# A two-layer transformer on one core: outputs between the two halves of a key projection, and transposed scores of two heads at a time in the last two steps of the second attention

## The diff under test

In `go_on` of the first attention TensorE makes the sums of squares between the two halves of projection 2, the output tiles 0 and 1 ahead of projection 3, the transposes of the shares between its halves, and tiles 2 and 3 behind it, ahead of the transposes of the logits. VectorE follows in that order, with the sum of tile 3 as its last piece. The product of the squared row sums and the epsilon goes from VectorE to GpSimd, as two operations. Behind the last batch, VectorE and GpSimd take the routing of the batch before it among the sums and ahead of the normalisation. In the last two steps of the second attention, TensorE takes fills in pairs, tile by tile in turn (two heads on two groups of rows), and the fills go over banks 0 to 5 instead of 3 to 5.

```diff
@@ -192,6 +192,7 @@
         square = diffT[:, 0, 0:PAIRS, :]
         attnT = sb("attnT", [P, PAIRS, T])
         eps_sum = sb("eps_sum", [P, UN])
+        eps_all = sb("eps_all", [P, UN])
         mean_sq = sb("mean_sq", [P, UN])
         rms = sb("rms", [P, UN])
         z = sb("z", [P, QT, D])
@@ -236,7 +237,7 @@
 
             sp.sem_inc(s.share_stored, 16)
             load_x(1)
-            sp.wait_ge(s.consts_set, 5)
+            sp.wait_ge(s.consts_set, 6)
             for b in range(B):
                 sp.dma_start(share_dram[E0 * REPS0:, b * T:b * T + T], diff[0:share_dram.shape[0] - E0 * REPS0, 1, :])\
                     .then_inc(s.ones_stored, 16)
@@ -411,20 +412,21 @@
             def go_on(b, logits, shares):
 
                 pe.wait_ge(s.exp_done, 2 * UN * (b + 1))
-                for half in range(2):
-                    project(b + 1, 2, half, 2 + half)
+                project(b + 1, 2, 0, 2)
                 square_sums(b)
-                pe.wait_ge(s.diffT_copied, UN * (b + 1))
+                project(b + 1, 2, 1, 3)
                 if logits:
+                    pe.wait_ge(s.diffT_copied, UN * (b + 1))
                     logits_forth(b - 1)
+                outputs(b, (0, 1))
+                pe.wait_ge(s.proj_read, 8 * (b + 1) + 4)
+                project(b + 1, 3, 0, 0)
                 if shares:
                     shares_forth(b - 2)
-                pe.wait_ge(s.proj_read, 8 * (b + 1) + 4)
-                for half in range(2):
-                    project(b + 1, 3, half, half)
+                project(b + 1, 3, 1, 1)
+                outputs(b, (2, 3))
                 if logits:
                     logits_back(b - 1)
-                outputs(b, range(QT))
                 first_scores(b + 1)
 
             for j in range(4):
@@ -598,10 +600,11 @@
             nc.vector.memset(nb.power[:], -0.5).then_inc(s.consts_set, 1)
             nc.vector.memset(nb.eps[:], EPS).then_inc(s.consts_set, 1)
             nc.vector.memset(power[:], -0.5).then_inc(s.consts_set, 1)
+            nc.vector.memset(eps_all[:], EPS).then_inc(s.consts_set, 1)
             nc.vector.memset(diff[:, 1, :], 1.0).then_inc(s.consts_set, 1)
             nc.vector.memset(behind[:], 1.0).then_inc(s.consts_set, 1)
             nc.vector.memset(ahead_of[:], 0.0).then_inc(s.consts_set, 1)
-            dve.wait_ge(s.consts_set, 7)
+            dve.wait_ge(s.consts_set, 8)
             for g in range(1, GROUPS):
                 nc.vector.memset(ahead_of[:, g, 0:g], 1.0).then_inc(s.consts_set, 1)
                 nc.vector.memset(behind[:, g, 0:g], 0.0).then_inc(s.consts_set, 1)
@@ -732,23 +735,22 @@
                     .then_inc(s.low_ready, 1)
 
             def go_on(b):
-                for half in range(2):
-                    products(b + 1, 2, half, 2 + half)
+                products(b + 1, 2, 0, 2)
+                mean_squares(b)
+                products(b + 1, 2, 1, 3)
                 low_part(b + 1, 1)
-                mean_squares(b)
+                sums(b, (0, 1))
                 for half in range(2):
                     products(b + 1, 3, half, half)
                 low_part(b + 1, 2)
-                sums(b, (0, 1))
+                sums(b, (2,))
                 low_part(b + 1, 3)
-                sums(b, (2, 3))
+                sums(b, (3,))
 
             def mean_squares(b):
 
-                nc.vector.scalar_tensor_tensor(eps_sum[:], rowsum[:, :, 0], EPS, rowsum[:, :, 0], ALU.mult, ALU.mult)\
-                    .then_inc(s.eps_ready, 1)
                 dve.wait_ge(s.sumsq_ready, b + 1)
-                dve.wait_ge(s.eps_ready, b + 1)
+                hold(dve, s.eps_ready, 2 * (b + 1), s.held)
                 nc.vector.scalar_tensor_tensor(mean_sq[:], ps[:, 6, 0:UN], 1.0 / P, eps_sum[:], ALU.mult, ALU.add)\
                     .then_inc(s.mean_ready, 1)
 
@@ -808,20 +810,28 @@
                 go_on(b)
             attend(B - 1, True, False, True)
             mean_squares(B - 1)
-            sums(B - 1, range(QT))
+            sigmoids(B - 2)
+            sums(B - 1, (0, 1))
+            compare(B - 2)
+            sums(B - 1, (2, 3))
             stats(B - 1)
-            sigmoids(B - 2)
+            shares(B - 2)
             results(B - 1)
             for i in range(2):
                 low_results(B - 1, i)
-            compare(B - 2)
-            shares(B - 2)
             sigmoids(B - 1)
             compare(B - 1)
             shares(B - 1)
 
         @block.gpsimd
         def _(pool):
+            def eps_sums(b):
+                pool.wait_ge(s.exp_done, 2 * UN * (b + 1))
+                wait(pool, s.mean_ready, b)
+                nc.gpsimd.tensor_tensor(eps_sum[:], rowsum[:, :, 0], rowsum[:, :, 0], ALU.mult).then_inc(s.eps_ready, 1)
+                hold(pool, s.eps_ready, 2 * b + 1, s.held)
+                nc.gpsimd.tensor_tensor(eps_sum[:], eps_sum[:], eps_all[:], ALU.mult).then_inc(s.eps_ready, 1)
+
             def mean_roots(b):
                 pool.wait_ge(s.mean_ready, b + 1)
                 nc.gpsimd.tensor_tensor(rms[:], mean_sq[:], power[:], ALU.pow).then_inc(s.rms_ready, 1)
@@ -868,6 +878,7 @@
                     sum_pairs(b - 2)
                     ranks(b - 2)
                 rotate(b + 1, 0)
+                eps_sums(b)
                 rotate(b + 1, 1)
                 mean_roots(b)
                 for j in (2, 3):
@@ -875,7 +886,7 @@
                 move_values(b + 1)
 
             pool.sem_inc(s.xn_free, 1)
-            pool.wait_ge(s.consts_set, 13)
+            pool.wait_ge(s.consts_set, 14)
             for j in range(4):
                 rotate(0, j)
             turn(0, False)
@@ -887,11 +898,13 @@
             finish(B - 2)
             sum_pairs(B - 3)
             ranks(B - 3)
+            eps_sums(B - 1)
             mean_roots(B - 1)
+            sum_pairs(B - 2)
+            ranks(B - 2)
             finish(B - 1)
-            for r in (B - 2, B - 1):
-                sum_pairs(r)
-                ranks(r)
+            sum_pairs(B - 1)
+            ranks(B - 1)
 
 
 First = namedtuple("First", "raw ident ident_dram loaded")
@@ -1387,6 +1400,13 @@
         def fill(b, g, f):
             return PER_BATCH * b + FILLS * g + f
 
+        def unscored(b, g):
+
+            return isinstance(b, int) and b == B - 1 and g >= 2
+
+        def bank_T(b, g, f):
+            return (3 + f) % 6 if unscored(b, g) else 3 + f % 3
+
         def over_batches(eng, before, step, after):
             def batch(b, last, more, routed):
                 for p in range(G):
@@ -1547,14 +1567,19 @@
             def free_scores_T(b, g, f):
                 if f == 0:
                     pe.wait_ge(peaks_loaded[g % 2], 32 * (G // 2 * b + g // 2 + 1))
-                wait(pe, s.exp_done, fill(b, g, f) - 2)
+                if not unscored(b, g) or g == 2 and f < 3:
+                    wait(pe, s.exp_done, fill(b, g, f) - 2)
+                elif g == 2 and f < 6:
+                    pe.wait_ge(s.max_ready, fill(B, 0, 0))
+                else:
+                    pe.wait_ge(s.exp_done, fill(b, g, f) - 5)
 
             def score_T(b, g, f, tile):
                 n, i = divmod(f, HG)
                 j, rows = (HG * g + i) // 2, stack_rows(1 - i % 2)
                 kt = ATT[n][tile]
                 col = ATT_COL[kt]
-                return nc.tensor.matmul(ps[:, 3 + f % 3, col:col + T - P * kt], k_stack[rows, j, P * kt:P * kt + P],
+                return nc.tensor.matmul(ps[:, bank_T(b, g, f), col:col + T - P * kt], k_stack[rows, j, P * kt:P * kt + P],
                                         q_stack[rows, j, P * kt:T], start=True, stop=True)
 
             def peak_rows(b, g):
@@ -1725,7 +1750,34 @@
                     if f == 7 and last:
                         output(b - 1, 3)
 
+            def products_of(b, tb, tg, f, last):
+                if f == 1:
+                    if tg:
+                        weigh(tb, tg - 1, 2)
+                    elif last:
+                        weigh(b - 1, G - 1, 2)
+                if f == 5:
+                    weigh(tb, tg, 0)
+                if f in (9, 10):
+                    weigh(tb, tg, 1, ((1,), (3,))[f - 9])
+
+            def step_in_pairs(b, p, tb, tg, last, more, routed):
+                for f in range(0, FILLS, 2):
+                    for g in (f, f + 1):
+                        free_scores_T(tb, tg, g)
+                    for tile in range(len(AT[f // HG])):
+                        for g in (f, f + 1):
+                            last_t = score_T(tb, tg, g, tile)
+                            if tile == len(AT[f // HG]) - 1:
+                                last_t.then_inc(s.st_ready, 1)
+                    for g in (f, f + 1):
+                        products_of(b, tb, tg, g, last)
+                        shared_bank(b, p, g, None, last, more, routed)
+
             def step(b, p, scored, weighed, last, more, routed):
+                if not scored:
```

(14 more changed lines are left out.)

## What the kernel has to compute

```python
def _L0_attn_ref(x, ...):  # x: (8, 512, 256); 4 half heads of 64, 2 heads of 128
    q = _apply_rope((x @ wq.T).reshape(b, t, NH2, HALF), cos, sin)
    k = _apply_rope((x @ wk.T).reshape(b, t, NH2, HALF), cos, sin)
    v = (x @ wv.T).reshape(b, t, H, 2 * HALF)
    probs = jax.nn.softmax(jnp.einsum('bhtd,bhsd->bhts', q, k) / SCALING, axis=-1)
    probs = probs.reshape(b, H, 2, t, t)
    diff = probs[:, :, 0] - lam * probs[:, :, 1]
    attn = jnp.einsum('bhts,bhsd->bhtd', diff, v)
    attn = attn * jax.lax.rsqrt(jnp.mean(attn * attn, axis=-1, keepdims=True) + EPS) * subln_weight
    return attn.transpose(0, 2, 1, 3).reshape(b, t, e) @ wout.T
...
def _L1_attn_ref(x, ...):            # 16 heads of 16
    scores = jnp.einsum('bhqd,bhkd->bhqk', q, k) / np.sqrt(HEAD_DIM).astype(np.float32)
    attn = jax.nn.softmax(jnp.where(causal, scores, -jnp.inf), axis=-1)
    out = jnp.einsum('bhqk,bhkd->bhqd', attn, v)
    return out.transpose(0, 2, 1, 3).reshape(B, S, N_HEADS * HEAD_DIM) @ Wo.T
...
x = _layernorm(x + _L0_attn_ref(x, ...), axis=-1)
x = _layernorm(x + _L0_ffn_ref(x, ...), axis=-1)     # 16 experts, 2 chosen inside 2 of 4 groups, one shared
x = _layernorm(x + _L1_attn_ref(x, ...), axis=-1)
x = _layernorm(x + _L1_ffn_ref(x, ...), axis=-1)     # 64 experts, 8 chosen, one shared
```

## Where the time went without the edit

| | |
|---|---|
| median of 3 runs | 2903.7 us (2897.02 to 2904.33) |
| profiled execution, its own time | 2903.81 us |
| its span in the trace | 2902.1 us |
| mean granted TensorE clock, share of full | 0.914 |
| busy share: PE / VectorE / ScalarE / GpSimd | 87% / 57% / 42% / 23% |
| first attention, about | 0 to 482 us |
| second attention, about | 1142 to 1765 us |

### One profiled run, no edit

One profiled execution on the slowest core, in us unless ns is written; L12 is line 12 of the kernel. 1 busy time (PEld: TensorE's weight loads), 2 busy tenths in 40 slices (PEclk: granted clock), 3 DMA queues, 4 the chain that ended last, 5 costly groups with the idle time before them and its releaser, 6 DMA issues. The chain is left out here.

```text
span 2902.1 us, 43360 instructions
## 1 busy us (share of the span) xinstructions
PE 2515.9 (87%) x11856; PEld 1864.0 (64%) x11856; DVE 1643.9 (57%) x3901; ACT 1213.9 (42%) x2422; POOL 659.4 (23%) x863
## 2 busy tenths in 40 slices
PE   6888875999999965777777766999999999999997
PEld 4556553877777753343434335888788878887886
DVE  5786773667676765666666633444544454445444
ACT  3444441555555532444444432333344434343342
POOL 1222221000000002333223221333233333333332
PEclk9999886999999986878778767999999999999999
DMA  3000102545454534434344313333343333333332
GB/s 119 15 13 13 17 5 55 148 124 137 122 136 117 137 95 123 127 101 107 95 109 112 91 30 93 113 114 114 89 129 112 116 106 114 114 101 109 114 110 77
DMA packets 117934, 280.84 MB, mean 97 GB/s; under 512 B 23496, under 2 KB 24264, under 8 KB 117208
## 3 DMA queue, kind: packets, MB, share of 16 engines
q1 hardware_dynamic: 117848, 279.82, 35.8%
HBM read 237.00 MB, written 34.11 MB: 93 GB/s over the span
## 5 line engine op out<-in xcount | busy, mean ns | idle before, releaser
L1285 POOL TENSOR_TENSOR moe1e_scaled<-moe1e_silu,moe1e_share 128x512 f32<-128x512 f32 x256 | 332.0, 1297 | 717.8 <-ACT moe1e_silu L1146 717.8
L1193 DVE TENSOR_TENSOR moe1e_act<-ps,moe1e_scaled 128x512 f32<-128x512 f32 x264 | 182.5, 691 | 494.1 <-POOL moe1e_scaled L1285 494.1
L1048 PE MATMUL ps<-xT_high,moe1e_guh 128*128 128x512 f32 (+1 forms) x1056 | 413.3, 391 | 17.0 <-DVE moe1e_gul L1180 15.7
L1048 PE MATMUL ps<-xT_high,moe1e_gul 128*128 128x512 f32 (+1 forms) x1056 | 411.6, 390 | 0.0
L1048 PE MATMUL ps<-xT_low,moe1e_guh 128*128 128x512 f32 (+1 forms) x1056 | 411.6, 390 | 0.0
L1162 ACT CAST moe1e_acth<-moe1e_act 128x512 fp32r<-128x512 f32 x264 | 164.1, 622 | 477.2 <-DVE moe1e_act L1193 477.2
L1918 DVE CUSTOM_DVE_ANT_0 ps<-ps,c_causal 128x384 f32<-128x384 f32 (+3 forms) x512 | 241.9, 514 | 175.3 <-PE ps L1544 173.1
L1797 ACT ACTIVATE c_probs<-ps 128x512 f32<-128x512 f32 (+1 forms) x384 | 189.5, 525 | 236.9 <-PE ps L1557 235.2
L1048 PEld LDWEIGHTS ps<-xT_high,moe1e_guh 128*128 128x128 f32 x1056 | 199.0, 188 | 62.7 <-issue 18.6
L1146 ACT ACTIVATE moe1e_silu<-ps 128x512 f32<-128x512 f32 x264 | 157.9, 598 | 193.8 <-PE ps L1048 193.8
L1203 DVE TENSOR_TENSOR moe1e_actl<-moe1e_act,moe1e_acth 128x512 fp32r<-128x512 f32 x264 | 182.0, 689 | 95.1 <-ACT moe1e_acth L1162 94.8
(11 more groups left out here) (262 smaller groups left out, 5103.4 us busy)
## 6 DMA issues: line engine op xcount, KB each, us to landing
moe1e_share<-share SPq DMA_DIRECT2D x256, 256.0 KB, 3.8
moe1e_raw<-in_units SPq DMA_DIRECT2D x128, 384.0 KB, 3.0
moe0e_share<-share SPq DMA_DIRECT2D x92, 512.0 KB
moe0e_raw<-in_units SPq DMA_DIRECT2D x92, 256.0 KB, 3.7
parts<-c_high SPq DMA_DIRECT2D x64, 256.0 KB, 3.0
c_q_stack<-parts SPq DMA_DIRECT2D x64, 192.0 KB, 3.5
c_k_stack<-parts SPq DMA_DIRECT2D x64, 192.0 KB, 4.5
parts<-c_low SPq DMA_DIRECT2D x32, 256.0 KB, 3.1
```

Source lines behind the costliest of these rows:

```text
L1048: last = nc.tensor.matmul(ps[:, 2 * h + part, :], a, x[:, c, ds(blk * BLOCK + h * T, T)], start=c == 0 and n == 0, stop=c == DC - 1 and n ...
L1193: nc.vector.tensor_tensor(act_all[:, k, h, :], ps[:, 2 * h + 1, :], scaled[:, h, :], ALU.mult)\
L1285: nc.gpsimd.tensor_tensor(scaled[:, h, :], silu[:, h, :], shares[:, T * h:T * h + T], ALU.mult)\
```

## Measured

The kernel needs nearly the same time, 0.29% more.

| | before | after |
|---|---|---|
| median of 20 runs each, alternating | 2905.9 us | 2915.9 us |
| ratio | | 1.0029, 95% interval 1.0017 to 1.0041 |
| span of the profiled execution | 2902.1 us | 2915.4 us |
| mean granted TensorE clock in it | 0.914 | 0.908 |
| GpSimd busy | 659.4 us | 666.2 us |

The change made the kernel slower by 0.3%: by the ratio 8.4 us on 2903.7 (4.9 to 11.9 by the interval). At the end of the second attention's last steps the changed kernel is 9.4 us behind (1722.8 and 1732.2 us), close to the ratio's 8.4; the other 3.9 us of the pair come later, in code that is the same in both.

A forecast was written before the change was run, and what follows sets the result against it. The prediction took TensorE to bound the reordered stretch of the first attention. Its terms: 2903.7 + 8 (seven transitions) - 2 (that attention's end) - 4 (second attention's last two steps) = 2906 us, range 2896 to 2915.

The forecast's parts named there:

- No gain was to be had there: First attention, projections to next scores: TensorE idles once, 0.36 us, so moving outputs cannot bring the scores forward by more.
- The wait: First attention's transitions: two tiles and transposes (2.5 us) cover a 4.1 us chain; scores start near 350.6 instead of 349.14.
- The cost of a transition: First attention, between batches: the row maximum starts 1.1 to 1.4 us later; seven transitions, about +8 us.
- an old hold of 0.5 us: First attention's transition: the row maximum, starting at 350.48 before the change, is held 0.5 us by the last sums.
- The end of the first attention: Routing of the last batch but one leaves the tail (3.80 us idle); normalisation held about 2.5 us; counted -2.
- The paired steps: Second attention's last two steps: paired scores and six banks let TensorE run ahead of the exponentials; -4 us.
- The sum: Whole kernel: 2903.7 + 8 - 2 - 4 = 2906 us; faster 0.20, same 0.54, slower 0.26.

## Looking back

### Why the prediction was right on the wait and too low in its sum

**The main cause.** The changed kernel takes 1.0029 times the time of the one before (1.0017 to 1.0041), and the cause is the order between two batches of the first attention. With that order alone undone the ratio is 1.0000 (0.9981 to 1.0019). The scores of the next batch need the rotated low part of the last key projection, which goes through VectorE, GpSimd, ScalarE and VectorE again in 4.0 us. Four output tiles used to cover that. Two of them now stand between the two key projections (the sums of squares stand between the halves of the first of them); the last projection ends some 2 us later, only about 2 us of work stand behind it, and TensorE waits:

```profile
360.54 0.80 PE L267 MATMUL ps<-a_high 64*128 64x512 f32 x2 [2.03 <-DVE a_low L734]
```

Moving those two tiles alone in the old kernel brings a wait of 1.8 us per transition and a ratio of 1.0030 (1.0007 to 1.0054).

**No gain was to be had there.** The prediction said that TensorE idled only 0.36 us in the transition between two batches, so that moving its work could win no more. That held: the wait of 0.36 us went, and the stretch got longer.

**The wait.** It forecast that the scores would start about 1.5 us later, by the place of the outputs. Counted from the first projection after the last weighted product (334.84 before, 344.53 after), they start after 14.3 us before and after 16.0 us now: 1.7 us. The wait itself was right. That the number is so near is in part luck: with the two tiles alone moved the scores start 1.2 us later, and the other 0.5 us come with the sums of squares, for which the prediction counted nothing.

**The cost of a transition was too small, and this is the term that failed.** The prediction took 1.1 to 1.4 us per transition, +8 us for seven (its own figures give 7.7 to 9.8), on the ground that the last tile's sums would hold the row maximum and that an old hold of 0.5 us would be saved. In the transition measured above the maximum comes 2.1 us later than before (17.7 against 15.6 us from the first projection), and it waits 0.90 us for the scores, not for the sums. Two things were left out: the sums of squares, and the clock. The scores behind the wait ran at the low level here, with 0.64 us for a product that takes 0.39 in the old kernel. This is not so in every transition, and with the two tiles alone moved a wait of 1.8 us left the scores at full clock, so the wait by itself does not bring it. Where they ran at full clock in the changed kernel the maximum came 1.0 us behind their start, against 1.3 before; so at full clock it would come about 1.4 us later, an estimate from these rows and the upper end of the forecast.

More of the attention runs at the low level, too. From batch 1 to batch 7 the stretch grew from 309.6 to 323.2 us (10.9 of the 13.6 us in the transitions, 2.8 between them), the clock in it fell from 0.94 to 0.90, and periods at 0.86 take 56.2 us where one at 0.94 takes 54.5. At like clock a batch costs 2.0 us more; the first of the six periods shows next to nothing (47.3 and 47.6 us), so by an estimate 10 of the 13.6 us go with the order and its wait and the rest with the clock. The record of the granted clock holds 0.5 and 1.0 and nothing else, so a mean such as 0.86 is a mix of the two. The Trainium skill, "TensorE: Matmul & The Clock Gate", section "What's actually happening", has the clock at 1.2 or 2.4 GHz and nothing between; the trace agrees.

**What the prediction did not see: the early sums of squares.** It counted nothing for them. At full clock they make the scores start 0.5 us later: 14.8 us after the first projection against 14.3 with the two output tiles put back behind the projection, and 16.0 against 15.5 with outputs and squares both moved in the old kernel instead of the outputs alone. TensorE waits 0.17 us of it for the weighted values ahead of the squares. Whether they also bring more time at the low clock is not settled. With the tiles put back and the squares left early the stretch is 4.6 us longer than before (2.4 with the whole old order restored) and the ratio is 1.0015 (0.9998 to 1.0033). With outputs and squares both moved in the old kernel it is 14.7 us longer, against 5.6 with the outputs alone; 6.7 of the 9.1 us between these two are busy time of TensorE, for the same products. The ratios, 1.0051 (1.0034 to 1.0068) and 1.0030 (1.0007 to 1.0054), do not tell the two apart.

**The end of the first attention: right.** Two microseconds were forecast, for routing work that leaves the tail, less what it holds up the normalisation. 2.2 came (43.3 to 41.1 us). TensorE's wait of 3.80 us in the tail is gone, and the transposes of the normalised values start 2.2 us later (14.7 us behind the last mean, against 12.5); the prediction had 2.5.

**The paired steps: wrong size, and one half of the reason wrong.** The prediction took 4 us off the last two steps of the second attention, because scores of two heads run beside each other and six banks (parts of the memory that takes TensorE's results) instead of three let TensorE run ahead. TensorE's busy time did fall, from 24.4 to 21.8 us, but the steps went only from 29.9 to 29.1. It hardly runs ahead: each weighted sum stands right behind a pair of scores in its order and waits there for the masks of earlier heads, 6.0 us in all where it was 3.3 before. The masks' own length matters little: with them cut to one column the steps took 29.8 us, at a lower clock. With the weighted sums one pair later in TensorE's order they took 22.3 us, in one execution. The Trainium skill, "PSUM — Partial Sum Buffer", section "Engine vs sequencer instructions", says that matmuls start and complete in program order. By that, a free bank behind a waiting product is of no use, and the runs agree: with the same six banks, the order alone gave 6.8 us, the higher clock that came with it included (0.79 against 0.62).

**The sum.** By the trace's stages it is +13.6 for six of the seven transitions with the batches around them, +0.6 for the seventh, -2.2 and -0.8; the ratio gives 8.4 us (4.9 to 11.9), or about 2912 us, inside the forecast range of 2896 to 2915 and near its upper end. The forecast was +2: slower was the right side, the transitions were put at 8 instead of 13.6, and the paired steps at 4 instead of 0.8. Stages that the change does not touch differ too: the second expert layer's weight loads span 1090.5 us before and 1093.1 after. So single terms of this size are read from stages and not from the total.

### What to carry to other kernels

When independent work is moved ahead of a producer, ask what it covered where it stood: here four output tiles covered a chain of 4 us over three engines, and moving two of them turned the cover into a wait. More banks help only if the engine's order puts the next producer (here the next scores) ahead of the consumer that waits (here the weighted sums); change the order first, then count the banks. Where a stretch's granted clock moves between its two levels, compare periods at like clock before a difference is put down to a wait.

### What was not expected of the hardware

The granted clock moves in steps that are as large as the effects. From the fourth batch on, the part between two transitions takes about 36.9 or 38.5 us, whichever order the transitions have, and in the changed kernel the scores start 16.0 or 17.6 us after the first projection. The longer time comes each time with one more stretch at the low level, late in that part or inside the transition, so such a stretch costs about 1.6 us in either place. Just behind the first row maximum it costs nothing that shows: the part takes 36.8 us before and after, at 0.91 and at 0.93. Three traces of the same changed order, 323.2, 324.7 and 325.4 us from batch 1 to batch 7, have these stretches in different batches. With outputs and squares moved in the old kernel, periods of one batch had a granted clock of 0.85 and took up to 58.1 us, while others of the same kernel ran at 0.97 in 54.6; what decides this isn't shown.

And with the weighted sums one pair later in the last two steps of the second attention, the granted clock rose from 0.62 to 0.79 while the waits fell, so that TensorE's busy time for the same products fell from 21.8 to 17.2 us: more than the 3.8 us of waits for masks that went.
